# Peer retrieval as one program over 16 token tiles, with half of the place one-hots made on ScalarE

## The diff under test

The five blocks become one block in which each engine walks over all 16 tiles, `t` from -3 to 15. In iteration `t` TensorE makes the similarities of tile `t+3` in the last round, VectorE the lists of tile `t+2` after the last round's weighing, while TensorE goes on with the down products of `t+1` and the up products of `t`; the lists of `t+1` are turned in the first round. The copies into `xT_old` and `turned_old` are gone; those tiles have two buffers instead. The norm of a batch is spread over three rounds. In rounds 1 and 3 of a tile ScalarE makes `hot_part` two rounds ahead: sixteen instructions for |place - iota| and one for relu(1 - that). VectorE keeps rounds 0 and 2 and all of `hot_tile`.

```diff
--- before.py
+++ after.py
@@ -2378,6 +2378,7 @@
 RN = P // (2 * CG)
 ROWS = 3
 PARTS = 3
+ACT_ROUNDS = (1, 3)
...
-        w_parts = sb("w_parts", [P, PARTS, QT, NK], BF16)
-        w_rest = sb("w_rest", [P, QT, NK])
-        xT = sb("xT", [P, KC, T])
-        xT_old = sb("xT_old", [P, KC, T])
-        turned = sb("turned", [P, ROWS, QT, NK])
-        turned_old = sb("turned_old", [P, 2, QT, NK])
-        sims = sb("sims", [P, QT, PH, 2, NK])
+        w_parts = sb("w_parts", [P, 2, PARTS, NK], BF16)
+        w_rest = sb("w_rest", [P, NK])
+        xn = sb("xn", [P, QT, D])
+        square = sb("square", [P, D])
+        xT = sb("xT", [P, 2, KC, T])
+        turned = sb("turned", [P, 2, ROWS, NK])
+        sims = sb("sims", [P, 2, PH, 2, NK])
...
+        LEAD = 3
+
+        def tiles():
+
+            for t in range(-LEAD, NT):
+                yield t, t >= 0, t + 1 if 0 <= t + 1 < NT else None, t + 2 if 0 <= t + 2 < NT else None, \
+                    t + 3 if t + 3 < NT else None
+
+        def begins(t):
+
+            return t + LEAD if t + LEAD < NT and (t + LEAD) % QT == 0 else None
...
+                def outer(r):
+
+                    if r % RN in ACT_ROUNDS:
+                        pe.wait_ge(sem("hot_part_act"), act_rounds(r))
+                    else:
+                        pe.wait_ge(sem("hot_part_dve"), dve_rounds(r))
+                    pe.wait_ge(sem("hot_w_ready"), r + 1)
+                    if r >= 2:
+                        pe.wait_ge(sem("weighted"), 2 * (r - 1))
...
+                def up_products(t):
+                    pe.wait_ge(sem("weighted"), 2 * RN * (t + 1))
+                    if t >= 1:
+                        pe.wait_ge(sem("x_added"), t)
+                    pe.wait_ge(sem("sims_stored"), 2 * min(t + LEAD + 1, NT))
...
+                def similarities(t):
+                    pe.wait_ge(sem("xT_ready"), KC * (t // QT + 1))
+                    if t >= LEAD:
+                        pe.wait_ge(sem("turned_stored"), 2 * (t - LEAD + 2) if t - LEAD + 1 < NT else 2 * NT)
+                    elif t:
+                        pe.wait_ge(sem("sims_stored"), 2 * t)
+                        pe.wait_ge(sem("turned_stored"), 2 * max(t - 1, 0))
+                    if t > LEAD:
+                        pe.wait_ge(sem("x_added"), t - LEAD)
...
+                def turn_lists(t):
+                    pe.wait_ge(sem("lists_ready"), t + 1)
+                    pe.wait_ge(sem("sims_stored"), 2 * min(t + 2, NT) - 1)
...
+                for t, live, t1, t2, t3 in tiles():
+                    for n in range(RN):
+                        if live:
+                            outer(t * RN + n)
+                        if n == 0 and t1 is not None:
+                            turn_lists(t1)
+                        if n in (1, 2) and begins(t) is not None:
+                            turn_x(begins(t), n - 1)
+                        if n == 3 and t3 is not None:
+                            similarities(t3)
+                        if t1 is not None:
+                            down_products(t1, range(n * STEPS, (n + 1) * STEPS))
+                    if live:
+                        up_products(t)
...
+                def store_turned(t):
+                    act.wait_ge(sem("lists_turned"), t + 1)
+                    if t >= 2:
+                        last = RN * (t - 1) - 1
+                        act.wait_ge(sem("hot_tile_ready"), last + 1)
+                        act.wait_ge(sem("hot_part_dve"), dve_rounds(last))
+                        act.wait_ge(sem("parts_ready"), t - 1)
...
+                def part_one_hot(r):
+
+                    t, n = divmod(r, RN)
+                    act.wait_ge(sem("turned_stored"), 2 * (t + 1))
+                    if r >= 2:
+                        act.wait_ge(sem("outer_ready"), r - 1)
+                    for i in range(CG):
+                        c = n * CG + i
+                        last = act.activation(hot_part[:, r % 2, i, :], iota[:, :], ACT.Abs, scale=-1.0,
+                                              bias=turned[:, t % 2, 0, c:c + 1])
+                    last.then_inc(sem("part_distances"), 1)
+                    act.wait_ge(sem("part_distances"), act_rounds(r))
+                    hot = hot_part[:, r % 2, :, :]
+                    act.activation(hot, hot, ACT.Relu, scale=-1.0, bias=1.0).then_inc(sem("hot_part_act"), 1)
...
+                for t, live, t1, t2, t3 in tiles():
+                    for n in range(RN):
+                        if n == 0 and t1 is not None:
+                            store_turned(t1)
+                        if n in (1, 2) and begins(t) is not None:
+                            copy_xT(begins(t), n - 1)
+                        if n == 3 and t3 is not None:
+                            store_sims(t3)
+                        if t1 is not None:
+                            gelu(t1, range(n * STEPS, (n + 1) * STEPS))
+                        r = t * RN + n + 2
+                        if 0 <= r < NT * RN and r % RN in ACT_ROUNDS:
+                            part_one_hot(r)
...
+                for t, live, t1, t2, t3 in tiles():
+                    for n in range(RN):
+                        if live:
+                            tile_weights(t * RN + n)
+                        if n == 1 and t1 is not None:
+                            split_weights(t1)
+                        if begins(t + 1) is not None and t >= 0:
+                            if n == 0:
+                                root(rstd, "var_ready", "rstd_ready", (t + 1 + LEAD) // QT)
+                            if n == 1:
+                                root(ssq, "ssq_ready", "rms_ready", (t + 1 + LEAD) // QT)
...
+                def one_hot(r):
+                    t, n = divmod(r, RN)
+                    cols = slice(n * CG, (n + 1) * CG)
+                    dve.wait_ge(sem("turned_stored"), 2 * (t + 1))
+                    if r >= 2:
+                        dve.wait_ge(sem("hot_w_ready"), r - 1)
+                        dve.wait_ge(sem("outer_ready"), r - 1)
+                    dve.tensor_tensor(hot_tile[:, r % 2, :, :], iota[:, 0:ET].unsqueeze(1).broadcast_to([P, CG, ET]),
+                                      turned[:, t % 2, 1, cols].unsqueeze(2).broadcast_to([P, CG, ET]),
+                                      ALU.is_equal).then_inc(sem("hot_tile_ready"), 1)
+                    if n not in ACT_ROUNDS:
+                        dve.tensor_tensor(hot_part[:, r % 2, :, :], iota[:, :].unsqueeze(1).broadcast_to([P, CG, P]),
+                                          turned[:, t % 2, 0, cols].unsqueeze(2).broadcast_to([P, CG, P]),
+                                          ALU.is_equal).then_inc(sem("hot_part_dve"), 1)
...
+                for t, live, t1, t2, t3 in tiles():
+                    for n in range(RN):
+                        r = t * RN + n
+                        if -1 <= r and r + 1 < NT * RN:
+                            one_hot(r + 1)
+                        if live:
+                            weigh(r)
+                        if n == 0 and t > 0:
+                            add_x(t - 1)
+                        if n == 3 and t2 is not None:
+                            largest(t2)
+                            largest_sums(t2)
+                            find_keys(t2)
+                            write_lists(t2)
+                        if begins(t + 1) is not None and t >= 0 and n < 3:
+                            (variances, mean_squares, rescale)[n]((t + 1 + LEAD) // QT)
+                add_x(NT - 1)
...
-                    if new is not None:
-                        norm_dve(core, dve, new, xn, stats, mv, rstd, extra=lambda c: rms(dve, c))
-                    if old is not None:
-                        one_hot(0)
-                    for q in range(QT):
-                        if old is not None:
-                            for n in range(RN):
-                                r = q * RN + n
-                                if r + 1 < QT * RN:
-                                    one_hot(r + 1)
-                                weigh(r)
-                                if n == 0 and q:
-                                    add_x(q - 1)
-                        if new is not None:
-                            make_lists(q)
-                    if old is not None:
-                        add_x(QT - 1)
-            core.fresh()
-
-        peer_block(0, None)
-        with nc.Fori(1, B) as b:
-            peer_block(b, b - 1)
-        peer_block(None, B - 1)
-
```

More of the change, by code:

```diff
@@ L2409, in peer_stage @@
     ps, sem = core.ps, core.sem
+    x = core.x
     with ExitStack() as ctx:
@@ L2446, in peer_stage, with weight_bank, act_rounds, dve_rounds @@
         ssq = sb("ssq", [P, QT])
-        xn = sims[:, 0, :, :, :].rearrange("p h a k -> p (h a k)").rearrange("p (q d) -> p q d", d=D)
-        square = sims[:, 1, 0:2, :, :].rearrange("p h a k -> p (h a k)")
         await_ahead(core, len(weights.loads))
```

(250 more changed lines are left out.)

230 lines of the change are left out of this document (removed).

## The computation

```python
xn = _rmsnorm(layernorm(x), norm_w)                                # b, t, d = 4, 512, 256
q = (xn @ w_q.T).reshape(b, t, H, 2, DK)                           # H, DK, K = 8, 128, 8
sim1 = jnp.einsum('bthd,hkd->bthk', q[..., 0, :], keys[:, :, 0, :])  # 64 keys
sim2 = jnp.einsum('bthd,hkd->bthk', q[..., 1, :], keys[:, :, 1, :])
s1, i1 = jax.lax.top_k(sim1, K)
s2, i2 = jax.lax.top_k(sim2, K)
all_idx = (i1[..., :, None] * NKEYS + i2[..., None, :]).reshape(b, t, H, K * K)
all_sc = (s1[..., :, None] + s2[..., None, :]).reshape(b, t, H, K * K)
fs, pk = jax.lax.top_k(all_sc, K)
fi = jnp.take_along_axis(all_idx, pk, axis=-1)                     # 64 of 4096 experts a token
wd = expert_down[fi]
wu = expert_up[fi]
hidden = jax.nn.gelu(jnp.einsum('btd,bthkd->bthk', xn, wd), approximate=False)
hidden = hidden * jax.nn.relu(fs)
x = x + jnp.einsum('bthk,bthkd->btd', hidden, wu)
```

## Where the time went without the edit

| what | us |
|---|---|
| median of 3 runs (lowest to highest) | 3099.84 (3091.84 to 3099.97) |
| the profiled execution's own time | 3107.52 |
| its span | 3105.7 |
| peer stage: first matmul, last VectorE addition | 2289.64, 3096.61 |
| list making of one tile on VectorE (first MAX8 to the end of the copy into `twice`) | 15.3 |
| `hot_part` on VectorE, one round, mean of one | 2.295 |
| TensorE, VectorE, ScalarE, GpSimd busy in 2340-2380 | 2.7, 35.8, 2.0, 1.0 |
| the same in 2640-2680 | 38.1, 39.5, 6.6, 20.7 |
| the same in 2720-2760 | 22.3, 26.3, 2.0, 11.3 |

### Its profile

How to read it: one execution, slowest core, us unless ns; L and a number is a source line. 1 busy time by engine, 2 the same in 40 slices (tenths; PEclk the granted TensorE clock), 3 DMA queues, 4 the chain that set the end, 5 groups by cost and what they waited for, 6 DMA issues and landing times. The chain is left out here.

```text
span 3105.7 us, 54987 instructions
## 1 busy us (share of the span) xinstructions
PE 2485.5 (80%) x21854; PEld 1931.2 (62%) x21854; DVE 1771.8 (57%) x4045; ACT 984.6 (32%) x1893; POOL 1163.4 (37%) x827
## 2 busy tenths in 40 slices
PE   4798999858873798887478889599973978879797
PEld 2566666636652677776335556366652867868696
DVE  2668777834535634332256775233238896968854
ACT  2764737313331522221145555222211102111010
POOL 0688888940000144443352330000002444544453
PEclk9999999979985899998789999799986989989898
DMA  2010101020000189998721110511000000000000
GB/s 90 28 42 14 54 2 55 1 81 34 2 15 28 43 289 307 315 323 229 236 74 35 43 42 2 223 40 64 1 1 1 2 2 2 2 2 2 2 2 28
DMA packets 100601, 214.14 MB, mean 69 GB/s; under 512 B 14708, under 2 KB 55928, under 8 KB 97912
## 3 DMA queue, kind: packets, MB, share of 16 engines
q1 hardware_dynamic: 78776, 151.95, 14.2%
q0 software_dynamic: 16528, 53.17, 6.2%
q10 hardware_dynamic: 5040, 5.47, 0.5%
HBM read 181.01 MB, written 29.53 MB: 68 GB/s over the span
## 5 line engine op out<-in xcount | busy, mean ns | idle before, releaser
L2630 POOL TENSOR_TENSOR pr_hot_w<-pr_hot_tile,pr_w_parts 128x512 bf16<-128x512 bf16 x192 | 324.5, 1715 | 260.1 <-DVE pr_hot_tile L2713 260.1
L518 POOL TENSOR_TENSOR ssm_h<-ssm_h,ssm_c_all 128x1024 f32<-128x1024 f32 x128 | 309.8, 2420 | 147.9 <-DVE ssm_h L543 147.7
L543 DVE TENSOR_TENSOR_SCAN ssm_h<-ssm_dA,ps 128x1024 f32<-128x1024 f32 x128 | 291.0, 2280 | 123.2 <-PE ps L248 89.4
L248 PEld LDWEIGHTS ps<-ssm_diag_b,ssm_uT 128*128 128x128 f32 x2048 | 258.3, 200 | 90.7 <-DVE ssm_h L543 47.8
L2177 POOL DMA_INDIRECT moe_xg<-x_rows_scratch,moe_token_row x192 | 187.6, 977 | 317.0 <-PE ps L2193 193.4
L248 PE MATMUL ps<-ssm_diag_b,ssm_uT 128*128 128x128 f32 x2048 | 263.4, 284 | 38.3 <-DVE ssm_h L543 38.3
L2501 PE MATMUL ps<-pr_xT_old,pr_down 128*128 128x128 f32 x2048 | 248.2, 282 | 26.3 <-issue 16.8
L2501 PEld LDWEIGHTS ps<-pr_xT_old,pr_down 128*128 128x128 f32 x2048 | 241.2, 197 | 34.0 <-issue 33.1
L2209 PE MATMUL ps<-moe_xgT,moe_weights 128*128 128x128 f32 x1536 | 202.2, 288 | 64.0 <-DMA moe_weights<-L_ffn_experts_dram 59.6
L2528 PE MATMUL ps<-pr_up,pr_act_h 128*128 128x256 f32 x1024 | 233.7, 391 | 9.4 <-DVE pr_act_h L2728 9.4
L2209 PEld LDWEIGHTS ps<-moe_xgT,moe_weights 128*128 128x128 f32 x1536 | 189.2, 201 | 74.2 <-issue 56.1
(11 more groups left out here) (337 smaller groups left out, 4482.7 us busy)
## 6 DMA issues: line engine op xcount, KB each, us to landing
moe_weights<-L_ffn_experts_dram SPq DMA_DIRECT2D x192, 384.0 KB, 6.0
y_rows_scratch<-moe_y SPq DMA_DIRECT2D x96, 256.0 KB, 6.5
ssm_c_all<-xdbl_scratch SPq DMA_DIRECT2D x16, 1024.0 KB, 4.7
ga_cT<-ctx_T_dram SPq DMA_DIRECT2D x4, 1601.0 KB, 6.5
ca_cT<-ctx_T_dram SPq DMA_DIRECT2D x4, 1601.0 KB
ca_cN<-ctx_dram SPq DMA_DIRECT2D x4, 1536.0 KB
sa_flipped<-rel_rows_scratch SPq DMA_DIRECT2D x1, 4096.0 KB, 16.6
pr_down<-L_ffn_down_T_dram POOLq DMA_DIRECT2D x1, 4096.0 KB, 24.5
```

What stands on the lines that cost most here:

```text
L248: last = pe.matmul(ps[:, HS * (s % 2) + i, q * P:(q + 1) * P], uT[:, d, q, :], diag_b[:, HS * part + i, q, :], start=True, stop=True)
L518: pool.tensor_tensor(hs, hs, c_all[:, HS * part:HS * (part + 1), :], ALU.mult)\
L543: dve.tensor_tensor_scan(h[:, s % RING_H, :, :].rearrange("p s t -> p (s t)"), dA[:, s % RING_A, :, :].rearrange("p s t -> p (s t)"), ps[: ...
L2630: last = pool.tensor_tensor(hot_w[:, r % 2, part, :, :], hot_tile[:, r % 2, :, :], w_parts[:, part, q, c * CG:(c + 1) * CG].unsqueeze(2) . ...
```

## Timing with the edit

Run time went down by 2.3%.

The kernel after takes 3027.64 us (median of 4 runs, 3023.72 to 3030.30); timed beside it on the same chip the kernel before took 3099.90 us. The ratio is 0.9772 (95% interval 0.9753 to 0.9790): 2.3% faster.

The account below looks back on a forecast made before the run. TensorE was to set the pace, 41 us a tile with waits. First outer product near 2345, thirteen tiles of 41 us, two at 37, the last about 33: near 2985; predicted 2988 us, range 2945 to 3035.

Parts of the forecast that it names:

- how the start would go: Start of the peer stage: tile 0's lists end near 2323 us, its down products and first outer product near 2345.
- TensorE sets the pace of a plain tile: Per tile in the peer stage: TensorE has 38.7 us of work, VectorE about 34; with 2.4 us of waiting, 41 us.
- what the wait costs: TensorE's wait for ScalarE's one-hot, 6.9 us long and wanted about 4.5 us after its start: about 2.4 us a tile.
- thirteen tiles of 41 us: Peer stage after tile 0's first outer product: thirteen tiles take 41 us each.
- the end: Last tiles of the peer stage: two without similarities at 37 us, the last about 33 us.
- The other side: ScalarE's one-hots take about twice as long, delaying gelu and down products: 49 us a tile, about 3110 us; slower 0.05.
- VectorE's fullness in the old blocks: Peer stage between block boundaries: VectorE full, 39.48 of 40 us; half the one-hots of places, 2 x 2.3 us a tile, move.

## Looking back

### Why the prediction was right in direction and range, and 40 us too low

**The measured outcome and its main cause.** The change took 71.7 us out of the peer stage. 53.6 us of them come from the start: retrieval of the first tile no longer waits until the lists of four tiles are made. TensorE's first down products came 98.9 us behind the stage's first matmul before (2382.74 against 2283.86) and come 41.0 us behind it now; the first up products came 152.1 us behind it and now come 98.4. Putting the lists of just one tile back ahead of the first down products cost 19.8 us of the stage, nearly all of it at the start; three tiles at that price would be 59 us, which is an estimate, since the other two were not put back. The twelve tiles behind the first up products won only 20.6 us, because two new waits (for a late one-hot on ScalarE, and for a square root ahead of ready work on GpSimd) ate most of what the dropped block boundaries gave: with both waits removed the same twelve tiles took 467.6 us, 74.2 less than before.

**Right: how the start would go.** The prediction put the end of tile 0's first outer product 61 us behind the stage's first matmul (2345 against 2284); it came after 61.3 us (2334.8 against 2273.5).

**Right: TensorE sets the pace of a plain tile (one without a norm), with ScalarE's one-hot in its way.** Predicted were 38.7 us of work and 2.4 us of waiting, 41 us; measured 41.1 to 42.2. ScalarE's one-hot was put at 6.9 us and takes 6.7 (4.78 and 1.92), and the wait is 2.2 us. VectorE was busy for 32.8 us a tile over twelve tiles, against about 34 predicted. With the late one-hot back on VectorE plain tiles took 37.9 to 38.6 us, which shows that the wait, with what it costs behind it, was the difference.

**Half right: what the wait costs.** The similarities behind it take 4.6 to 5.3 us instead of 3.6, which the prediction did not have. The granted clock tells why. It is the third number from the end of these rows by stretch (stretch, its length, busy us of TensorE, its weight loads, VectorE, ScalarE and GpSimd, granted clock, DMA). The first two are of the changed kernel, before the wait and behind it; the last is of the kernel with ScalarE's one-hot in round 1 only, the same place without a wait:

```profile
2607.00:2621.00 14.00, 14.00 (x291) 13.63 (x291) 12.53 (x12) 7.34 (x22) 9.60 (x11) 1.00 0.01 4
2623.36:2628.00 4.64, 4.64 (x101) 2.81 (x102) 3.19 (x10) 0.92 (x2) 2.12 (x3) 0.63 0.00 0
```

```profile
2606.00:2609.30 3.30, 3.30 (x9) 1.39 (x9) 3.30 (x4) 0.60 (x1) 3.30 (x3) 1.00 0.03 5
```

Behind 2.2 us without work TensorE was granted 0.63 of its full clock over 4.64 us, a mix of its two levels, 1.2 and 2.4 GHz: 0.50 from 2624.70 to 2626.70 and 1.00 again from 2627.70. In the wait itself it was still 1.00. Without the wait it stayed at 1.00. The Trainium skill's "TensorE: Matmul & The Clock Gate" (What's actually happening) describes a clock held low until activity releases it; the rows agree. That the sum for a tile still came out near is partly luck, because other terms were a little smaller than predicted: two of its four pairs of down products take 3.57 us instead of 3.77, and its transposes 0.48 us instead of 0.8.

**Wrong: thirteen tiles of 41 us.** This step gave 533 us; they took 573.6 (2334.8 to 2908.4). Three of the thirteen are longer, about 52.4 us each: those in which the norm of the next batch is made. The prediction gave the norm no term at all, took every one of the thirteen tiles for a plain one, and says nothing of GpSimd's queue. There the norm's square root stands ahead of the next round's `hot_w`. The `hot_tile` for that `hot_w` was ready at 2507.0, but GpSimd waited for the root's operand, which VectorE makes, until 2517.07 and started `hot_w` at 2518.46. The outer product came 6.49 us late; the second root did the same a round later, 4.45 us. The Trainium skill's "Perfetto Trace Analysis" (Tensor Engine Instruction) says that GpSimd's queue is strictly first in, first out; the trace agrees. Three tiles with 11.4 us too much are 34 of the missing 40.6 us; the other ten took 41.6 us on average instead of 41, which is the rest. With the two roots issued one round later the stage took 710.5 us instead of 741.5, 31.0 less, and a tile with a norm 43.8 us.

**Right: the end.** The two tiles without similarities were put at 37 us and take 36.7; the last was put at 33 and takes 33.2.

**The other side.** The slower outcome that the prediction named, about 3110 us, needed one-hots of twice the length on ScalarE. They took 6.7 us, so it did not come near. Its price was added up loosely: 8 us more on thirteen tiles would have given 3092 us, and 3110 needs the two tiles without similarities to grow as well.

**A step that went unasked: was ScalarE's help needed?** The prediction took VectorE's fullness in the old blocks (39.5 of 40 us) as a reason to move work off it. With all one-hots of places back on VectorE the stage took 714.2 us, 27.2 less than with half of them on ScalarE. So one program alone takes 99 us out of the stage (813.2 to 714.2), and moving both rounds' one-hots gave 27 of them back. With both new waits removed (the roots one round later, and ScalarE making only the one-hot that it has time for) the stage took 680.1 us: 61.4 us less, against 61.8 for the two gains added up. So those two waits held back 61.4 us from a change that won 71.7.

### What to carry to other kernels

When blocks become one pipelined program, write for each engine the order of its queue, and look at every instruction that waits for another engine: what stands behind it waits too, as a 1.42 us root, waiting for its operand, held an outer product up by 6.5 us. Before work is moved to an idle engine, set its start and its length against the time at which it is wanted: 6.7 us of one-hot that is made beside the up products cost nothing, the same 6.7 us with 4.5 us to go cost TensorE 2.2 us and the clock behind it. That an engine is full in an old schedule is no proof that it will be the limit in the new one.

### What the hardware showed that was not expected

GpSimd's three `hot_w` products of a round take 3.04 us while VectorE makes no `hot_part` one-hot, and 4.97 us where they start beside one (mean of one product 1.715 us in the kernel before, 1.333 us after). Two rounds of a plain tile in the timeline of the kernel after:

```profile
2616.12 3.04 POOL L2668 TENSOR_TENSOR pr_hot_w<-pr_hot_tile,pr_w_parts 128x512 bf16<-128x512 bf16 x3 [0.68 <-issue]
...
2617.40 2.38 DVE L2786 TENSOR_TENSOR pr_act_h<-pr_act_h,ps 128x512 f32<-128x512 f32 x2 [1.42 <-PE ps L2506]
...
2620.27 2.29 DVE L2774 TENSOR_TENSOR pr_hot_part<-pr_iota,pr_turned 128x2048 bf16<-128x2048 f32 x1
2620.50 4.97 POOL L2668 TENSOR_TENSOR pr_hot_w<-pr_hot_tile,pr_w_parts 128x512 bf16<-128x512 bf16 x3 [1.34 <-issue]
```

Weighing, with one operand in PSUM, runs beside the first and does not slow it; a one-hot, with both operands in SBUF, runs beside the second. There only the first of the three products is long, 2.97 us; the other two, which start behind the one-hot's end, take 1.04 us each, as all three do in the first round. The first product is stretched by 1.93 us, and the one-hot ran beside it for 2.06 us: GpSimd did next to nothing until the one-hot was done. The Trainium skill's "GPSIMD Engine Reference" (Specifications) says that GpSimd's way into SBUF is shared with VectorE and contended by VectorE instructions with two SBUF inputs; the rows agree. No run here turned on it: in the plain tiles GpSimd was not what TensorE waited for.
